# Third expert layer: the mask of the chosen expert's units taken from a comparison on VectorE instead of a TensorE product

## The chip, the cores and the metric

The kernel runs on one core of a Trainium2 chip. A core has five engines that run side by side and wait for each other by semaphores: TensorE (PE, with its weight loads as PEld), VectorE (DVE), ScalarE (ACT), GpSimd (POOL) and SyncE (SP), beside the DMA engines. The metric is the device time of one launch in microseconds; the median of several runs counts.

## The reference

Four pairs of a graph layer and an expert layer work on 3327 nodes of 128 features. The change is in the third expert layer: 32 experts of 32 hidden units each, of which every node uses the one with the largest router logit (the first of them on a tie). As the kernel computes it:

```python
n = layernorm(x)                                   # 3327 x 128
e = argmax(n @ router_w.T + router_b, axis=-1)     # one of 32 experts
x = x + relu(relu(n @ W1[e] + b1[e]) @ W2[e] + b2[e])   # hidden 32
```

## The kernel before, in words

The nodes are padded to 26 tiles of 128. The kernel is a chain of stages; each opens a block in which every engine has its own program, and the engines meet between blocks. The third expert layer is `moe32_layer` (L1954), made of three stages.

The first, `norm_project_stage` (L1975), normalizes the tiles, transposes them into XT (features on partitions) and makes the router logits LG, 32 for each node. It also loads the weights and the matrix SPREAD through SP's queue. SPREAD has a row for each expert: in chunk k it is 1 at the 32 hidden units that are this expert's.

The second, `moe_route_stage` (L1976, defined at L1832) in its mode "argmax", chooses. VectorE runs `choose` (L1821): five instructions over 26 x 32 values per partition (L1825 to L1829), which give the largest logit, the places where it stands, the number of the first of them, and a one-hot row. TensorE then transposes the 26 one-hot tiles, 32 rows each (L1883), and ScalarE copies them as bf16 into OHT, experts on partitions and nodes along the row (L1875), in seven groups.

The third stage computes all 32 experts densely: 32 times 32 hidden units are 1024, eight chunks of 128 units (HT = 8). A turn of the loop takes two tiles, 256 nodes, and there are 13 turns. VectorE first splits the second bias into three bf16 parts (L2029, L2031), clears the end of OHT (L2032) and casts SPREAD to bf16 (L2033), which lets TensorE begin. For chunk k of a turn:

- up: TensorE multiplies W1's chunk with the 256 nodes of XT in float32 into the first half of bank k mod 4 (L1989);
- spread: it multiplies SPREAD's chunk with the nodes' one-hot columns in bf16 into the bank's second half (L1991); the result is 1 where a unit belongs to the node's expert. The semaphore `hidden` counts it;
- relu: ScalarE adds the bias and writes the chunk G0 to SBUF (L2021);
- mask: VectorE multiplies G0 with the second half of the bank and writes G (L2042);
- down: TensorE multiplies the two halves of G with W2's chunk (L2005), adding up over the chunks in two banks.

TensorE's order is written out by hand: up and spread run LAG = 3 chunks ahead of down, and four buffers are in turn. After the eighth down TensorE adds the second bias, chosen by OHT, with six small products (L2010). VectorE waits for them and adds the tile to the nodes (L2046); its masks of the next turn are queued behind this, and TensorE waits for it ahead of the turn's first down (L2002).

The first expert layer has a dense loop too (class `Dense`, L1887 on): up at L1902, gelu on ScalarE at L1932, down at L1919, adding on VectorE at L1949.

Of the kernel before, what the change touches and what calls it, by code (L numbers as in the profile page):

```python
# [21 lines left out]
F32 = mybir.dt.float32  # L22
BF16 = mybir.dt.bfloat16
# [5 lines left out]
ALU = mybir.AluOpType  # L29
# [77 lines left out]
def bcast_last(ap, n):  # L107

    return ap.unsqueeze(2).to_broadcast([ap.shape[0], ap.shape[1], n])
# [1722 lines left out]
def moe_route_stage(nc, K, name, LG, E, W, mode, OHT=None):  # L1832

    ctx, sb, sem = open_stage(nc, name)
    with ctx:
        OH = sb("onehot", [P, 2, T, E], F32)
        REST = sb("rest", [P, T, E], F32)
        S = sb("s", [P, 7, T], F32)  # L1840
        dve, act_in, act_out, pe_in, pe_out = sem("dve"), sem("act_in"), sem("act_out"), sem("pe_in"), sem("pe_out")
        taken = sem("taken")
        groups = [(t, min(4, T - t)) for t in range(0, T, 4)]
        with nc.Block() as block:

            @block.vector
            def _(v):
                link = Link(v, dve)
                if mode == "argmax":
                    choose(nc, K, link, LG[:], E, S[:, 4, :], W[:], S[:, 5, :])  # L1850
                    nc.vector.sem_inc(pe_in, 1)
                    return
                choose(nc, K, link, LG[:], E, S[:, 4, :], OH[:, 0], S[:, 5, :])

                link(nc.vector.scalar_tensor_tensor(REST[:], OH[:, 0], -3e38, LG[:], ALU.mult, ALU.add))
                choose(nc, K, link, REST[:], E, S[:, 6, :], OH[:, 1], S[:, 5, :])
                nc.vector.tensor_tensor(S[:, 0, :], S[:, 6, :], S[:, 4, :], ALU.subtract).then_inc(act_in, 1)
                v.wait_ge(act_out, 1)
                link(nc.vector.tensor_scalar(S[:, 2, :], S[:, 1, :], 1.0, None, ALU.add))
                link(nc.vector.reciprocal(S[:, 2, :], S[:, 2, :]))  # L1860
                link(nc.vector.tensor_tensor(S[:, 3, :], S[:, 1, :], S[:, 2, :], ALU.mult))
                for k in range(2):
                    last = nc.vector.tensor_tensor(OH[:, k], OH[:, k], bcast_last(S[:, 2 + k, :], E), ALU.mult)
                link(last)
                link(nc.vector.tensor_tensor(W[:], OH[:, 0], OH[:, 1], ALU.add))

            @block.scalar
            def _(act):
                if mode == "top2":
                    act.wait_ge(act_in, 1)  # L1870
                    nc.scalar.activation(S[:, 1, :], S[:, 0, :], ACT.Exp).then_inc(act_out, 1)
                else:
                    for g, (t, k) in enumerate(groups):
                        act.wait_ge(pe_out, g + 1)
                        nc.scalar.activation(OHT[:, t * P:(t + k) * P], K.PS[0:E, g, 0:k * P], ACT.Copy).then_inc(taken, 1)  # L1875

            @block.tensor
            def _(pe):
                if mode == "argmax":
                    pe.wait_ge(pe_in, 1)  # L1880
                    for g, (t, k) in enumerate(groups):
                        for j in range(k):
                            last = nc.tensor.transpose(K.PS[0:E, g, j * P:(j + 1) * P], W[:, t + j, :], K.IDENT[:])  # L1883
                        last.then_inc(pe_out, 1)
# [69 lines left out]
def moe32_layer(nc, K, D):  # L1954
# [3 lines left out]
    with ctx:  # L1958
# [8 lines left out]
        SP16 = sb("spread16", [E, HT, P], BF16)  # L1967
        LG = sb("logits", [P, T, E], F32)
        W = sb("onehot", [P, T, E], F32)
# [5 lines left out]
        moe_route_stage(nc, K, "f2r", LG, E, W, "argmax", OHT=OHT)  # L1975
        sems, _, sem = open_stage(nc, "f2m")  # L1976
        with sems:
# [3 lines left out]
            with nc.Block() as block:  # L1981

                @block.tensor
                def _(pe):
                    pe.wait_ge(ready, 1)

                    def up(k, nodes):

                        nc.tensor.matmul(K.PS[:, k % RING, 0:2 * P], W1[:, k * P:(k + 1) * P], K.XT[:, nodes],  # L1989
                                         start=True, stop=True)  # L1990
                        nc.tensor.matmul(K.PS[:, k % RING, 2 * P:4 * P], SP16[:, k, :], OHT[:, nodes],  # L1991
                                         start=True, stop=True).then_inc(hidden, 1)
# [32 lines left out]
                def _(v):  # L2025
# [7 lines left out]
                    nc.vector.tensor_copy(SP16[:], SPREAD[:]).then_inc(ready, 1)  # L2033
# [3 lines left out]
                    with v.Fori(0, T // 2) as c:  # L2037
                        for k in range(HT):
                            v.wait_ge(active, HT * c + k + 1)

                            v.wait_ge(used, HT * c + k + 1)
                            nc.vector.tensor_tensor(G[:, k % RING, :], G0[:, k % RING, :],  # L2042
                                                    K.PS[:, k % RING, 2 * P:4 * P], ALU.mult).then_inc(chosen, 1)
                        v.wait_ge(biased, c + 1)
                        x = K.X[:, bass.ds(2 * c, 2), :]
                        nc.vector.scalar_tensor_tensor(x, K.PS[:, 4:6, 0:P], 0.0, x, ALU.max, ALU.add).then_inc(added, 1)  # L2046
# [894 lines left out]
```

## Time and profile before

| | |
|---|---|
| median of 3 runs | 2227.01 us (2226.69 to 2228.59) |
| the profiled execution | 2222.45 us |
| its span | 2220.4 us |
| TensorE, busy in the span | 1751.2 us (79%) |
| VectorE | 1312.6 us (59%) |
| ScalarE | 1013.9 us (46%) |
| GpSimd | 405.8 us (18%) |
| mean granted TensorE clock | 0.893 |
| first to last mask of the third expert stage | 1712.7 to 1860.8 us |

The shares are means over many stages. What a change in one stage is worth has to be read from that stage. In the rows, times are in microseconds from the start of the span, and a mean or median of one instruction is in ns; PEclk is the granted TensorE clock as a share of 2.4 GHz. Matmul ends are modelled, so starts are compared. A float32 product is recorded as two instructions.

### The profile page before, as it was taken

To read this page: it belongs to the slowest core of one execution; us is meant where nothing else is said; L and a number is where in the kernel's file an instruction comes from. 1 tells how busy PE (TensorE), PEld (TensorE's weight loads), DVE (VectorE), ACT (ScalarE), POOL (GpSimd) and SP (SyncE) were. 2 spreads that over 40 slices of the span, in tenths; PEclk is the share of its full clock that TensorE was granted. 3 is DMA by queue.
4 is the path that set the end of the run, shared out by engine and by line. 5 is a ranking of instruction groups with operands and counts; after the bars stand their busy time and mean duration, and the time that the engine had idled before them with its cause. 6 is when DMAs were issued, how large, how long until landed. Compare 5 with 4: busy or idle time off the path is not lost. (4 is left out here: it accounts for less than half of the span.)

```text
span 2220.4 us, 34982 instructions
## 1 busy us (share of the span) xinstructions
PE 1751.2 (79%) x10750; PEld 1342.1 (60%) x10750; DVE 1312.6 (59%) x3191; ACT 1013.9 (46%) x1189; POOL 405.8 (18%) x434
## 2 busy tenths in 40 slices
PE   4588798898873778499999859913996998899485
PEld 2244455555553667389999847812554665799465
DVE  5644999999987333655666621116224325688455
ACT  2422999999973324333333225402331332655121
POOL 1000000000002625312333332264001001003224
PEclk8799899999985899799999979955996999999788
DMA  2886322222311152791000047710000000301142
GB/s 103 325 312 247 71 55 55 70 66 56 91 52 39 60 159 80 214 289 39 10 12 12 9 122 194 199 47 23 0 0 22 0 0 0 78 11 54 40 113 64
DMA packets 178579, 188.41 MB, mean 85 GB/s; under 512 B 72698, under 2 KB 159467, under 8 KB 174406
## 3 DMA queue, kind: packets, MB, share of 16 engines
q1 hardware_dynamic: 163357, 145.61, 21.6%
q0 software_dynamic: 14576, 39.44, 6.5%
q10 hardware_dynamic: 576, 2.52, 0.3%
q8 instruction: 35, 0.57, 0.1%
q14 instruction: 35, 0.28, 0.0%
HBM read 124.08 MB, written 64.28 MB: 85 GB/s over the span
## 5 line engine op out<-in xcount | busy, mean ns | idle before, releaser
L747 ACT ACTIVATE head_loop_step<-head_loop_scores,head_loop_turn_bigd 128x1664 fp8e4<-128x1664 f32 x240 | 380.0, 1672 | 0.1
L832 PE MATMUL psum<-head_loop_masked,head_loop_parts 128*102 128x512 fp8e4 (+1 forms) x1664 | 334.1, 356 | 52.3 <-DVE head_loop_masked L788 50.0
L832 PEld LDWEIGHTS psum<-head_loop_masked,head_loop_parts 128*102 128x102 bf16 x1664 | 189.1, 132 | 193.2 <-issue 99.7
L788 DVE TENSOR_TENSOR head_loop_masked<-head_loop_step,edge 128x416 uint32<-128x416 uint32 x416 | 228.3, 591 | 7.2 <-ACT head_loop_step L747 6.9
L1236 ACT ACTIVATE cosine_probs<-psum 128x512 f32<-128x512 f32 x169 | 100.9, 597 | 206.5 <-PE psum L1397 205.3
L807 DVE TENSOR_SCALAR head_loop_step<-head_loop_scores,head_loop_negd 128x1664 uint8<-128x1664 f32 x176 | 191.1, 1086 | 0.7 <-DVE head_loop_negd L769 0.7
L1420 PEld LDWEIGHTS psum<-g_x,cosine_masked 128*128 128x128 f32 x1352 | 174.4, 191 | 10.3 <-issue 2.1
L1420 PE MATMUL psum<-g_x,cosine_masked 128*128 128x129 f32 x1352 | 180.3, 276 | 0.0
L1397 PE MATMUL psum<-normed_t,g_qt 128*128 (+1 forms) x684 | 177.0, 382 | 3.7 <-DVEq L1263 3.7
L1270 DVE SCALAR_TENSOR_TENSOR cosine_masked<-edge,cosine_probs 128x512 f32<-128x512 f32 (+1 forms) x169 | 121.0, 716 | 82.7 <-ACT cosine_probs L1236 38.4
L1811 PE MATMUL psum<-g_hp,weighted_weights 128*128 128x129 f32 x1352 | 160.5, 279 | 7.4 <-DVE weighted_weights L1752 7.1
L1811 PEld LDWEIGHTS psum<-g_hp,weighted_weights 128*128 128x128 f32 x1352 | 156.3, 195 | 9.7 <-DVE weighted_weights L1752 9.3
L572 ACT ACTIVATE a_edges<-edge 128x1664 uint16 x52 | 82.6, 1590 | 168.1 <-DVE edge L598 97.9
L586 PE MATMUL psum<-g_xall,a_edges 128*128 128x408 bf16 x676 | 126.8, 345 | 41.1 <-ACT a_edges L572 37.6
L358 PE MATMUL psum<-ident,normed 128*128 128x128 f32 x156 | 33.0, 371 | 139.7 <-DVE normed L291 139.7
L336 POOL TENSOR_TENSOR f0p_moments<-f0p_moments,neg_half 128x8 f32<-128x8 f32 (+2 forms) x8 | 11.5, 1435 | 659.5 <-DVE f0p_moments L279 659.5
L586 PEld LDWEIGHTS psum<-g_xall,a_edges 128*128 128x128 fp8e4 x676 | 63.7, 96 | 103.8 <-issue 49.2
L1397 PEld LDWEIGHTS psum<-normed_t,g_qt 128*128 128x128 f32 x684 | 117.7, 192 | 13.2 <-DVEq L1263 3.9
L1752 DVE SCALAR_TENSOR_TENSOR weighted_weights<-weighted_scaled,weighted_v,edge 128x1024 f32<-128x1024 f32 (+2 forms) x104 | 108.3, 1083 | 29.0 <-ACT weighted_scaled L1637 14.8
L586 PE MATMUL psum<-g_xs,a_edges 128*128 128x387 bf16 x676 | 114.2, 331 | 14.1 <-ACT a_edges L572 14.1
L1637 ACT ACTIVATE weighted_scaled<-g_scores,weighted_u 128x1024 f32<-128x1024 f32 (+2 forms) x104 | 99.0, 984 | 54.8 <-DVE weighted_weights L1752 54.3
L358 PEld LDWEIGHTS psum<-ident,normed 128*128 128x128 f32 x156 | 26.4, 198 | 147.8 <-DVE normed L291 144.4
(432 smaller groups left out, 2936.8 us busy)
## 6 DMA issues: line engine op xcount, KB each, us to landing
normed<-in_adj SPq DMA_DIRECT2D x12, 1664.0 KB, 8.7
g_a<-in_adj SPq DMA_DIRECT2D x11, 1664.0 KB, 8.7
expert_slots<-zero SPq DMA_DIRECT2D x1, 14336.0 KB, 52.9
block_results<-zero SPq DMA_DIRECT2D x1, 14336.0 KB, 52.5
head_loop_scores<-head_scores SPq DMA_DIRECT2D x16, 832.0 KB, 4.6
head_loop_parts<-head_parts SPq DMA_DIRECT2D x16, 663.0 KB, 7.3
head_parts<-g_xall SPq DMA_DIRECT2D x1, 5304.0 KB, 20.0
edge<-in_adj SPq DMA_DIRECT2D x3, 1664.0 KB, 10.3
```

Source lines behind the costliest of these rows:

```text
L586: last = nc.tensor.matmul(K.PS[:, q, 0:n], ED[:, q, j, :].bitcast(FP8), moving(j), start=(j == 0), stop=(j == T - 1))
L747: nc.scalar.activation(ST[:, slot, :].bitcast(FP8), SB[:, q, :], ACT.Sigmoid, bias=BT[:, q, j:j + 1], scale=BIG, saturate=False).then_inc( ...
L788: nc.vector.tensor_tensor(ME[:, (T * q + j) % MRING, :].rearrange("p (t i) -> p t i", i=P).bitcast(U32), ST[:, slot, :].rearrange("p (t i) ...
L807: nc.vector.tensor_scalar(ST[:, (T * q + j) % RING, :], SB[:, q, :], ND[:, j, bass.ds(2 * pair + q, 1)], float(ONE8), ALU.is_ge, ALU.mult) ...
L832: last = nc.tensor.matmul(K.PS[0:C, 4 * q + b, 0:n], XH[:, q, j, :], ME[:, slot, at:at + n].bitcast(FP8), start=(j == 0), stop=(j == T - 1))
L1236: nc.scalar.activation(PB[:, g % RING, :], K.PS[:, g % RING, :], ACT.Exp).then_inc(expd, 1)
L1270: nc.vector.scalar_tensor_tensor(PA[:, g % RING, :].rearrange("p (a n) -> p a n", a=2), K.EDGE[:, bass.ds(2 * c, 2), 2 * g:2 * g + 2, :].r ...
L1397: last = nc.tensor.matmul(K.PS[:, g % RING, :].rearrange("p (a b i) -> p b a i", a=2, b=2)[:, b], QT[:, (2 * g + b) * P:(2 * g + b + 1) * ...
L1420: last = nc.tensor.matmul(K.PS[:, 5 + a, 0:P + 1], PA[:, g % RING, (2 * a + b) * P:(2 * a + b + 1) * P], X1[:, 2 * g + b, :], start=(g == ...
L1637: nc.scalar.activation(TS[:, k % TRING, 0:n], SB[:, cols(g)], ACT.Copy, scale=U[:, j:j + 1])\
L1752: nc.vector.scalar_tensor_tensor(W[:, k % RING, 0:m * P].rearrange("p (t i) -> p t i", i=P), TS[:, k % TRING, 0:m * P].rearrange("p (t i) ...
L1811: last = nc.tensor.matmul(K.PS[:, 3 * (g % 2) + i // 3, (i % 3) * C:(i % 3 + 1) * C], W[:, k % RING, i * P:(i + 1) * P], HP[:, j, 0:C], st ...
```

## The change

The route stage becomes `first_expert_stage`. VectorE stops at the number of the chosen expert (counted from -32 to -1), one for each node. To have these numbers on all partitions, it multiplies the identity with them into 26 diagonal tiles in bf16 (seven instructions), TensorE multiplies a matrix of ones with each group of four (seven products), and ScalarE copies the result to EB, the expert of each node, the same on every partition. GpSimd writes the 32 expert numbers down a column (ROWS), and TensorE multiplies the eight chunks of SPREAD with it; VectorE copies the outcome to EP, the expert of each hidden unit. The one-hot rows OHT, still wanted for the second bias, are now seven comparisons of EB with ROWS on 32 partitions.

In the loop the spread product is gone, and the mask is one VectorE instruction that compares EB with the unit's EP and multiplies with the relu's output. `hidden` is counted by the up product. The cast of SPREAD to bf16 is left out.

```diff
-def moe_route_stage(nc, K, name, LG, E, W, mode, OHT=None):
+def first_expert_stage(nc, K, name, LG, E, EB, OHT, SPREAD, EP):
...
+            @block.gpsimd
+            def _(pool):
+                nc.gpsimd.iota(ROWS[:], pattern=[[1, 1]], base=-E, channel_multiplier=1,
+                               allow_small_or_imprecise_dtypes=True).then_inc(rows_ready, 1)
+                nc.gpsimd.memset(ONE16[:], 1.0).then_inc(rows_ready, 1)
...
+                link(nc.vector.tensor_reduce(S[:, 0, :], LG[:], AX.X, ALU.max))
+                link(nc.vector.tensor_tensor(EQ[:], LG[:], bcast_last(S[:, 0, :], E), ALU.is_equal))
+                link(nc.vector.tensor_tensor(EQ[:], EQ[:], iota, ALU.mult))
+                link(nc.vector.tensor_reduce(S[:, 1, :], EQ[:], AX.X, ALU.min))
+                for t, k in groups:
+                    nc.vector.tensor_tensor(DG[:, t:t + k, :], bcast_mid(K.IDENT[:], k), bcast_last(S[:, 1, t:t + k], P),
+                                            ALU.mult).then_inc(diag_ready, 1)
+                v.wait_ge(units_out, 1)
+                nc.vector.tensor_copy(EP[:], K.PS[:, 7, 0:EP.shape[1]])
+                v.wait_ge(rows_ready, 2)
+                for g, (t, k) in enumerate(groups):
+                    v.wait_ge(taken, g + 1)
+                    nc.vector.tensor_scalar(OHT[:, t * P:(t + k) * P], EB[0:E, t * P:(t + k) * P], ROWS[:], None, ALU.is_equal)
...
+                    nc.scalar.activation(EB[:, t * P:(t + k) * P], K.PS[:, g, 0:k * P], ACT.Copy).then_inc(taken, 1)
...
+                pe.wait_ge(rows_ready, 2)
+                for k in range(EP.shape[1]):
+                    last = nc.tensor.matmul(K.PS[:, 7, k:k + 1], SPREAD[:, k, :], ROWS[:], start=True, stop=True)
+                last.then_inc(units_out, 1)
+                for g, (t, k) in enumerate(groups):
+                    pe.wait_ge(diag_ready, g + 1)
+                    nc.tensor.matmul(K.PS[:, g, 0:k * P], ONE16[:], DG[:, t:t + k, :].rearrange("p t i -> p (t i)"),
+                                     start=True, stop=True).then_inc(spread_out, 1)
...
                         nc.tensor.matmul(K.PS[:, k % RING, 0:2 * P], W1[:, k * P:(k + 1) * P], K.XT[:, nodes],
-                                         start=True, stop=True)
-                        nc.tensor.matmul(K.PS[:, k % RING, 2 * P:4 * P], SP16[:, k, :], OHT[:, nodes],
                                          start=True, stop=True).then_inc(hidden, 1)
...
-                    nc.vector.tensor_copy(SP16[:], SPREAD[:]).then_inc(ready, 1)
+                    nc.vector.sem_inc(ready, 1)
...
-                            nc.vector.tensor_tensor(G[:, k % RING, :], G0[:, k % RING, :],
-                                                    K.PS[:, k % RING, 2 * P:4 * P], ALU.mult).then_inc(chosen, 1)
+                            nc.vector.scalar_tensor_tensor(G[:, k % RING, :], EB[:, bass.ds(2 * P * c, 2 * P)], EP[:, k:k + 1],
+                                                           G0[:, k % RING, :], ALU.is_equal, ALU.mult).then_inc(chosen, 1)
```

## Rows read from the trace of the kernel before

**Rows 1.** Busy time by stretch: PE, PEld, DVE, ACT, POOL; PEclk, DMA share, GB/s.

```profile
1740.00:1760.00 20.00, 19.20 (x107) 12.18 (x106) 7.05 (x18) 6.62 (x14) 0.00 (x0) 1.00 0.00 0
```

**Rows 2.** Groups of instructions, 1708 to 1870 us: busy us, mean ns, idle before.

```profile
L2021 ACT ACTIVATE f_relu<-psum,f_b 128x256 f32<-128x256 f32 x104 | 49.2, 473 | 103.6 <-PE psum L1991 103.6
L2042 DVE TENSOR_TENSOR f_chosen<-f_relu,psum 128x256 f32<-128x256 f32 x104 | 40.6, 419 | 55.4 <-ACT f_relu L2021 53.2 <-issue 2.2
```

**Rows 3.** Order of time, third expert loop: start, duration, engine, line.

```profile
1755.60 0.60 PE L1989 MATMUL psum<-normed_t,f_w 128*128 x2
...
1756.13 0.28 PE L1991 MATMUL psum<-f_oht,f_spread 32*128 x1
...
1756.34 0.71 PE L2005 MATMUL psum<-f_w,f_chosen 128*128 128x128 f32 x4
...
1760.74 0.60 PE L1989 MATMUL psum<-normed_t,f_w 128*128 x2
```

**Rows 4.** Order of time, dense loop of the first expert layer.

```profile
760.13 0.60 PE L1902 MATMUL psum<-normed_t,f_w 128*128 x2
...
760.56 0.61 PE L1919 MATMUL psum<-f_w,f0m_dense_hidden 128*128 128x128 f32 x4
...
760.76 0.47 ACT L1932 ACTIVATE f0m_dense_hidden<-psum,f_b 128x256 f32<-128x256 f32 x1 [0.41 <-PE psum L1902]
...
767.15 0.60 PE L1902 MATMUL psum<-normed_t,f_w 128*128 x2
```

**Rows 5.** Order of time, third expert loop, the start of two turns.

```profile
1751.17 0.70 PE L1989 MATMUL psum<-normed_t,f_w 128*128 x2
1751.39 0.42 DVE L2046 SCALAR_TENSOR_TENSOR nodes<-psum,nodes 128x256 f32 x1 [4.13 <-PE psum L2010]
...
1752.00 1.42 DVE L2042 TENSOR_TENSOR f_chosen<-f_relu,psum 128x256 f32<-128x256 f32 x4 [0.18 <-issue]
...
1752.48 0.71 PE L2005 MATMUL psum<-f_w,f_chosen 128*128 128x128 f32 x4 [0.40 <-DVE f_chosen L2042]
...
1762.56 0.70 PE L1989 MATMUL psum<-normed_t,f_w 128*128 x2
```

**Rows 6.** Groups of VectorE's instructions over the whole span.

```profile
L1949 DVE SCALAR_TENSOR_TENSOR nodes<-psum,f_weights,nodes 128x128 f32 x64 | 19.5, 347 | 43.3 <-PE psum L1919 43.3
...
L1752 DVE SCALAR_TENSOR_TENSOR weighted_weights<-weighted_scaled,weighted_v,edge 128x512 f32<-128x512 f32 x26 | 18.1, 749 | 4.7 <-ACT weighted_scaled L1637 4.4 <-PE psum L1811 0.2
...
L2225 DVE SCALAR_TENSOR_TENSOR nodes<-normed,pair_share,nodes 128x128 f32<-128x128 f32 x42 | 11.6, 347 | 45.2 <-DMA normed_t<-block_results,pair_rows 45.2
...
L1654 DVE TENSOR_SCALAR g_scores<-g_scores 128x512 f32<-128x512 f32 x1 | 0.4, 426 | 0.1
```

**Rows 7.** Order of time, route stage and the start of the loop.

```profile
1700.94 1.02 DVE L1829 TENSOR_TENSOR f_onehot<-iota,f2r_s 128x832 f32<-128x832 f32 x1
...
1706.56 1.43 ACT L1875 ACTIVATE f_oht<-psum 32x512 bf16<-32x512 f32 x3 [0.27 <-PE psum L1883]
...
1709.91 0.68 DVE L2033 CAST f_spread<-f_spread 32x1024 bf16<-32x1024 f32 x1
...
1710.65 1.22 PE L1989 MATMUL psum<-normed_t,f_w 128*128 128x256 f32 x2 [3.32 <-DVE f_spread L2033]
```

**Rows 8.** Busy time by stretch, for the granted clock.

```profile
744.00:746.00 2.00, 2.00 (x15) 1.90 (x15) 0.62 (x2) 0.94 (x3) 1.69 (x2) 0.97 0.19 66
814.00:816.00 2.00, 1.34 (x8) 0.85 (x6) 0.58 (x2) 0.91 (x2) 0.94 (x1) 1.00 0.44 159
...
1720.00:1721.00 1.00, 1.00 (x5) 0.46 (x5) 0.00 (x0) 0.04 (x1) 0.00 (x0) 0.83 0.03 8
```

**Rows 9.** Order of time, start of the dense loop of the first expert layer.

```profile
739.09 2.93 PE L1902 MATMUL psum<-normed_t,f_w 128*128 128x256 f32 x6 [0.51 <-DVE nodes L2191]
...
741.81 1.06 PE L1919 MATMUL psum<-f_w,f0m_dense_hidden 128*128 128x128 f32 x4
...
742.67 1.06 PE L1902 MATMUL psum<-normed_t,f_w 128*128 x2
```

More of the change, by code:

```diff
@@ L1829, in choose @@
     link(nc.vector.tensor_tensor(onehot, iota, bcast_last(first, E), ALU.is_equal))
-def moe_route_stage(nc, K, name, LG, E, W, mode, OHT=None):
+def first_expert_stage(nc, K, name, LG, E, EB, OHT, SPREAD, EP):
     ctx, sb, sem = open_stage(nc, name)
     with ctx:
[L1838 to L1842, printed above, removed]
+        EQ = sb("eq", [P, T, E], F32)
+        S = sb("s", [P, 2, T], F32)
+        DG = sb("diagonals", [P, T, P], BF16)
+        ONE16 = sb("ones16", [P, P], BF16)
+        ROWS = sb("expert_rows", [E, 1], F32)
+        dve, rows_ready, diag_ready, spread_out, taken = (sem("dve"), sem("rows_ready"), sem("diag_ready"), sem("spread_out"),
+                                                          sem("taken"))
+        units_out = sem("units_out")
         groups = [(t, min(4, T - t)) for t in range(0, T, 4)]
         with nc.Block() as block:
+            @block.gpsimd
[3 more added lines that the diff above has]
+                nc.gpsimd.memset(ONE16[:], 1.0).then_inc(rows_ready, 1)
             @block.vector
@@ L1848, in _ @@
                 link = Link(v, dve)
[L1849 to L1863, printed above, removed]
@@ L1864, in _ @@
-                link(last)
-                link(nc.vector.tensor_tensor(W[:], OH[:, 0], OH[:, 1], ALU.add))
+                iota = bcast_mid(K.IOTA[:, 0:E], T)
+                link(nc.vector.tensor_reduce(S[:, 0, :], LG[:], AX.X, ALU.max))
+                link(nc.vector.tensor_tensor(EQ[:], LG[:], bcast_last(S[:, 0, :], E), ALU.is_equal))
+                link(nc.vector.tensor_tensor(EQ[:], EQ[:], iota, ALU.mult))
+                link(nc.vector.tensor_reduce(S[:, 1, :], EQ[:], AX.X, ALU.min))
@@ L1867, in _ @@
             @block.scalar
             def _(act):
[L1869 to L1875, printed above, removed]
+                for g, (t, k) in enumerate(groups):
+                    act.wait_ge(spread_out, g + 1)
+                    nc.scalar.activation(EB[:, t * P:(t + k) * P], K.PS[:, g, 0:k * P], ACT.Copy).then_inc(taken, 1)
@@ L1877, in _ @@
             @block.tensor
             def _(pe):
[L1879 to L1884, printed above, removed]
+                pe.wait_ge(rows_ready, 2)
+                for k in range(EP.shape[1]):
+                    last = nc.tensor.matmul(K.PS[:, 7, k:k + 1], SPREAD[:, k, :], ROWS[:], start=True, stop=True)
@@ L1887 @@
+                last.then_inc(units_out, 1)
+                for g, (t, k) in enumerate(groups):
+                    pe.wait_ge(diag_ready, g + 1)
+                    nc.tensor.matmul(K.PS[:, g, 0:k * P], ONE16[:], DG[:, t:t + k, :].rearrange("p t i -> p (t i)"),
+                                     start=True, stop=True).then_inc(spread_out, 1)
 class Dense:
@@ L1966, in moe32_layer @@
         SPREAD = sb("spread", [E, HT, P], F32)
-        SP16 = sb("spread16", [E, HT, P], BF16)
         LG = sb("logits", [P, T, E], F32)
-        W = sb("onehot", [P, T, E], F32)
+        EB = sb("expert_of_node", [P, NP], F32)
+        EP = sb("expert_of_unit", [P, HT], F32)
         OHT = sb("oht", [E, NP + 2 * P], BF16)
@@ L1974, in moe32_layer @@
         norm_project_stage(nc, K, "f2p", K.R[:, 16:48], E, 4, lambda t, k: LG[:, t:t + k, :], bias=K.BR[:, 16:48], loads=loads)
-        moe_route_stage(nc, K, "f2r", LG, E, W, "argmax", OHT=OHT)
+        first_expert_stage(nc, K, "f2r", LG, E, EB, OHT, SPREAD, EP)
         sems, _, sem = open_stage(nc, "f2m")
```

## The prediction

> **What bounds the kernel now.** I read the busy time by stretch first, then the groups of instructions of the third expert stage, then its order of time. In the loop of that stage TensorE is busy 19.20 of 20 us at a granted clock of 1.00, which is its upper level, 2.4 GHz, while VectorE has 7.05 and ScalarE 6.62 us of work [rows 1]. ScalarE's relu takes 473 ns and VectorE's masking 419 ns, 104 times each, and each sits idle mostly for the engine in front of it [rows 2]. So here TensorE's order of work is the time. One step of it reads: up at 1755.60, spread at 1756.13, down at 1756.34; the fourth up after the first starts at 1760.74 [rows 3]. A step is so 5.14 / 4 = 1.285 us: 0.53 for the up, 0.21 for the spread and 0.54 for the down. The same two products without a spread between them are in this trace too, in the dense loop of the first expert layer: up at 760.13, down at 760.56, and the eighth up after the first at 767.15 [rows 4]. A step there is 7.02 / 8 = 0.878 us, 0.43 for the up and 0.45 for the down. The shapes agree: 256 columns up, two times 128 down, all float32. So the spread costs a step 1.285 - 0.878 = 0.41 us: its own slot of 0.21 and some 0.1 at each side, where TensorE goes over to bf16 and back.
>
> The other thing to see is the turn. There are 13 turns of 8 steps; a turn lasts from the up at 1751.17 to the same up at 1762.56, 11.39 us [rows 5]. At its start TensorE has to wait: VectorE adds the finished tile at 1751.39, masks the first chunk at 1752.00, and only then does the first down start, at 1752.48, 1.31 us after the up [rows 5]. That chain is VectorE's, and the spread that lies in it is covered.
>
> **The change, part by part.** *Steady pairs.* Of the eight spreads of a turn seven stand between a down and an up that follow one another, and leave with 0.41 us each: 2.86 us. The eighth lies in the wait at the start of the turn: nothing.
>
> *The masking.* It becomes one instruction with three inputs, all in SBUF, and a scalar per partition. Such instructions took 347 ns at 128 columns and 749 at 512 [rows 6]; between them, at 256, that gives 0.48 us, against 0.42 now. In the pairs this hides: from an up's start to its relu's start are 0.63 us [rows 4], so relu, mask and a hop of 0.06 end at 0.63 + 0.47 + 0.48 + 0.06 = 1.64 us, and the down that needs it comes three pairs and an up later, 3 x 0.878 + 0.43 = 3.06 us. At the start of the turn it doesn't hide: 0.06 more, and I put 0.05 for the register of the moving address on VectorE (0 to 0.1, as 0.18 us of issue stand there now [rows 5]). Bounds: 0.35, the spacing of the four queued masks in their 1.42 us [rows 5], and 0.75, the 512-column row [rows 6]; I take 0.48, as the nearest rows frame it. VectorE reads SBUF in place of PSUM; a 128-column row from PSUM and one from SBUF took 347 and 347 ns [rows 6], so I count no gain. The Trainium skill, "VectorE: DVE Perf Modes", section on the TRN2 errata, gives a PSUM source 120 cycles and an SBUF one 58; by that an estimated 65 ns would go at each of the thirteen turns, 0.8 us in all, which the two rows do not show.
>
> A full turn is then 11.39 - 2.86 + 0.11 = 8.64 us, and twelve turns gain 12 x 2.75 = 33.0 us.
>
> *The first turn* runs partly at the lower clock, 1.2 GHz. It lasts from 1710.65 [rows 7] to two turns before 1751.17, 1728.39: 17.74 us. The granted clock got over to its upper level at about 1720.2 (0.83 in the microsecond from 1720 [rows 8]), 9.5 us after the loop began. In the dense loop the first up was at 739.09 [rows 9], and the window from 744 shows 0.97 [rows 8], so about 4.9 us. At the lower level an up or a pair of downs takes 0.86 (741.81 to 742.67 [rows 9]), a pair 1.72. After the change four ups and the first down take 5 x 0.86 = 4.3, with the hop 4.5 us. If the clock rises after 4.9 us, 0.23 pairs more are done by then, and 6.77 x 0.878 = 5.9 and the turn's end, 8.64 - 1.42 - 0.45 - 7 x 0.878 = 0.62, follow: 11.4 us, a gain of 6.3. If it rises after 9.5 us, 2.9 pairs are done, and the turn takes 13.7: a gain of 4.0. Were it up from the start, nearly 9 us remain: a gain of 8.7. I take 6.3, as the dense loop's instructions are those that stay.
>
> *The route stage.* VectorE's fifth instruction, at 1700.94 [rows 7], is replaced by seven diagonals (six of 512 columns, one of 256). Queued 256-column products are 0.35 apart [rows 5], and 256 more columns cost (749 - 347) / 384 x 256 = 0.27 [rows 6]: 6 x 0.62 + 0.35 = 4.1, to 1705.0. The copy of the eight unit numbers lies between nothing and the 0.35 of a 128-column row [rows 6]; I take 0.2. Seven comparisons on 32 partitions follow; one input of 512 columns took 426 ns [rows 6], with a scalar some 0.48: 6 x 0.48 + 0.35 = 3.2, to 1708.4. TensorE's seven products and ScalarE's seven copies (1.43 us for three [rows 7]) follow the diagonals 0.62 us apart; behind the last one come a product, under the 0.86 of an up at the lower clock [rows 9], and a copy, to about 1706.4, ahead of the last comparison. POOL's two constants and TensorE's eight one-column products lie beside the four choosing instructions before 1700.94, of 1.02 us each like the fifth [rows 7]; should they be late, VectorE asks for their results only after its diagonals, 4.1 us on. Now the stage ends with ScalarE at 1706.56 + 1.43 = 1707.99 [rows 7]. So it is 0.4 later, between 0.5 earlier (comparisons 0.3 apart) and 2.5 later (comparisons of 0.75, the 512-column row with three inputs [rows 6]). The cast of the spread matrix, 0.68 with its start 0.7 us [rows 7], leaves the way to the first up. Together 0.3 us gained. No DMA is added or moved: the spread matrix is loaded as before, and SP's queue stays.
>
> **Sum:** 33.0 + 6.3 + 0.3 = 39.6 us. The profiled execution took 2222.45 us with a span of 2220.4; it would take 2182.9. The median of the runs is 2227.01, 4.6 above it, and my forecast is against that: **2187.4 us**.
>
> **The rivals.** *Only the slot goes.* If down and up keep their 0.53 and 0.54, for instance because a hop between the weights of two different matrices stays, each pair gains 0.21 [rows 3]: 84 pairs 17.6, the first turn's seven at the lower clock about 2.9, the start 0.3: 20.8 us, to 2206.2. Against it stands the dense loop [rows 4], which changes matrices in the same way. The Trainium skill, "TensorE: Matmul & The Clock Gate", section "Back-to-back issue gap", gives a warm matmul its columns over 2.4 GHz and 2.5 ns, 109 ns for 256 columns; as an estimate 104 of them would be 11.4 us and the time 2215.6. The step in [rows 3] puts already 0.21 on the spread.
>
> *Slower: the clock.* TensorE now stands idle about 0.4 us at the start of a turn [rows 5]; afterwards it is 0.11 for the chain and 0.3 for the spread that no longer fills it more, about 0.8 of 8.64 us. Should the granted clock fall for this, or not rise in the first turn, a pair takes 1.72 and a turn 1.42 + 7 x 1.72 + 2 x 1.09 = 15.6 us, 7.0 more. From 5.7 of the twelve turns on the gain is gone; with all thirteen it is 2187.4 + 12 x 7.0 + 6.3 = 2277.7. For it speaks that the clock rose late here; against it that TensorE kept 1.00 with 1.34 of 2 us busy [rows 8].
>
> *No change: the mask on VectorE becomes the step.* It would have to take 1.28 us at 256 columns, where 512 took 749 ns [rows 6], or the chain of 1.64 us would have to pass 3.06. Then 2227.
>
> **Chances and range.** Forecast 0.86, only the slot 0.08, the clock 0.04, no change 0.02. A measurement of this kernel tells about 0.2%, 4.5 us, from no change; the first two are faster by more than that, so 0.94 faster, 0.02 the same, 0.04 slower. The range takes in the mask's bounds with the register's (twelve turns of -0.18 to +0.32: -2.2 to +3.8), the clock's (-2.4 to +2.3), the route stage's (-0.9 to +2.1) and the runs' spread (-0.3 to +1.6): 2181 to 2197. The rivals outside it hold 0.14.
>
> **What would show it.** Up to up 0.88 us in the steady steps, turns of 8.6 us, the mask near 0.48 us, the first down 1.4 us after its up, the clock up about 5 us after the loop's start, the loop starting within 1 us of 1710.3. A pair of 1.07 shows the first rival right, a granted clock of 0.50 within the loop the second; VectorE without idle time between masks would prove the sum wrong.

## The result, and the profile of the changed kernel

The changed kernel takes **2188.53 us** (median of 4 runs, 2184.55 to 2190.91); the kernel before, run beside it on the same chip, 2227.8 (4 runs, 2226.69 to 2229.8). The ratio is 0.9821, with a 95% interval of 0.9803 to 0.9838. The forecast was 2187.4, the range 2181 to 2197: time and direction were right. The profiled execution took 2187.25 us, with a span of 2185.4.

The two profiled spans differ by 35.0 us only. The changed code doesn't account for all of that: the normalizing stage ahead of it, the same in both kernels, starts at 1669.7 us in the trace before and at 1675.2 after. So I count from there to the first instruction of the stage that follows (L302 in both), and call this the stage time: 1669.7 to 1866.09 before, 196.39 us; 1675.2 to 1833.08 after, 157.88 us. The difference is **38.5 us**, where the sum of the prediction was 39.6; 5.5 us of later start and 2.0 us that the unchanged rest was shorter make the 35.0.

The steady loop, by busy time in one stretch (columns as in [rows 1], to which the row answers):

```profile
1740.00:1760.00 20.00, 18.20 (x126) 16.09 (x126) 9.04 (x20) 8.71 (x20) 0.00 (x0) 1.00 0.00 0
```

In the same 20 us TensorE starts 126 recorded products instead of 107; the clock stays at its upper level, and TensorE now stands idle 1.8 us, at the two starts of a turn that fall in. The groups, which answer to [rows 2]:

```profile
L2007 PE MATMUL psum<-f_w,f_chosen 128*128 128x128 f32 x416 | 64.7, 279 | 10.8 <-DVE f_chosen L2044 10.8
L2044 DVE SCALAR_TENSOR_TENSOR f_chosen<-f_expert_of_node,f_expert_of_unit,f_relu 128x256 f32<-128x256 f32 x104 | 47.2, 483 | 30.4 <-ACT f_relu L2023 25.7 <-issue 4.7
```

The mask takes 483 ns. What is new stands in the first line: the down products wait 10.8 us in all for VectorE, and VectorE's own line has 4.7 us of issue where it had 2.2. In order of time, the end of one turn and the start of the next (answers to [rows 3] and [rows 5]):

```profile
1743.42 0.50 PE L2012 MATMUL psum<-f_b_parts,f_oht 32*128 32x128 bf16 x6
...
1743.86 0.70 PE L1993 MATMUL psum<-normed_t,f_w 128*128 x2
1744.10 0.42 DVE L2048 SCALAR_TENSOR_TENSOR nodes<-psum,nodes 128x256 f32 x1 [2.66 <-PE psum L2012]
...
1744.91 1.67 DVE L2044 SCALAR_TENSOR_TENSOR f_chosen<-f_expert_of_node,f_expert_of_unit,f_relu 128x256 f32<-128x256 f32 x4 [0.39 <-issue]
...
1745.45 0.71 PE L2007 MATMUL psum<-f_w,f_chosen 128*128 128x128 f32 x4 [0.89 <-DVE f_chosen L2044]
...
1745.99 0.60 PE L1993 MATMUL psum<-normed_t,f_w 128*128 x2
...
1746.87 0.60 PE L1993 MATMUL psum<-normed_t,f_w 128*128 x2
```

Up to up is 0.88 us in the pairs. The first down of the turn starts 1.59 us after its up (1745.45 - 1743.86), and the mask stands 0.39 us of issue behind the add. The adds follow one another at 8.81 to 8.84 us, twelve times from 1726.42 to 1832.34. The route stage and the start of the loop, in order of time (answers to [rows 7]):

```profile
1706.46 4.04 DVE L1864 TENSOR_TENSOR f2r_diagonals<-ident,f2r_s 128x512 bf16<-128x512 f32 x7
...
1710.42 0.16 DVE L1867 COPY f_expert_of_unit<-psum 128x8 f32<-128x8 f32 x1
1710.49 2.71 DVE L1871 TENSOR_SCALAR f_oht<-f_expert_of_node,f2r_expert_rows 32x512 bf16<-32x512 f32 x7
...
1715.20 1.22 PE L1993 MATMUL psum<-normed_t,f_w 128*128 128x256 f32 x2 [4.16 <-DVEq L2035]
```

And the granted clock, by stretches of a microsecond (answers to [rows 8]): it reaches its upper level some 4 us after the loop's first up.

```profile
1718.00:1719.00 1.00, 1.00 (x5) 0.82 (x4) 0.63 (x2) 0.47 (x1) 0.00 (x0) 0.50 0.00 0
1719.00:1720.00 1.00, 1.00 (x7) 0.95 (x7) 0.63 (x2) 0.47 (x1) 0.00 (x0) 0.82 0.00 0
```

### The profile page after: what moved, and what is told of

Its sections match the earlier page's. It is cut to its first block and busy times, and to the rows that moved or that the text cites. A ratio compares the mean times of both kernels' runs of the same rounds, so it can differ in the third digit from the quotient of the medians.

```text
span 2185.4 us, 34765 instructions
## 1 busy us (share of the span) xinstructions
PE 1711.3 (78%) x10640; PEld 1340.4 (61%) x10640; DVE 1324.2 (61%) x3204; ACT 1014.4 (46%) x1189; POOL 404.8 (19%) x436
## 5 line engine op out<-in xcount | busy, mean ns | idle before, releaser
L1270 DVE SCALAR_TENSOR_TENSOR cosine_masked<-edge,cosine_probs 128x512 f32<-128x512 f32 (+1 forms) x169 | 121.0, 716 | 83.7 <-ACT cosine_probs L1236 39.6
```

Of the source, the lines that this page charges most:

```text
L1270: nc.vector.scalar_tensor_tensor(PA[:, g % RING, :].rearrange("p (a n) -> p a n", a=2), K.EDGE[:, bass.ds(2 * c, 2), 2 * g:2 * g + 2, :].r ...
```

## The experiments

Two questions stood open. Why did the spread cost 0.41 us in each pair, twice its slot? And why does a turn take 8.83 us, not 8.64? The first five runs ask the first, the next three the second; the last three try what follows from the answers. Stage times are counted as above, each from the one trace of its run. A time of a single run moves by some us with the unchanged stages ahead: in the 13 traces the normalizing stage starts anywhere between 1669.7 and 1680.0 us. From there to the first up the six runs that share the changed stages up to that point agree to 0.03 us.

| kernel | median us (runs) | stage us | turn us | pair us |
|---|---|---|---|---|
| before | 2227.01 (3) | 196.39 | 11.39 | 1.285 |
| after | 2188.53 (4) | 157.88 | 8.83 | 0.878 |
| spread kept | 2227.38 (10) | 199.77 | 11.7 | 1.285 |
| 16 columns, bf16, 32 rows | 2216.26 (1) | 188.71 | 10.98 | 1.19 |
| 16 columns, float32, 32 rows | 2241.54 (1) | 213.03 | 12.44 | 1.40 |
| 16 columns, bf16, 128 rows | 2200.79 (1) | 168.91 | 9.6 | 0.99 |
| before, spread on 128 rows | 2191.72 (4) | 165.54 | 9.32 | 0.99 |
| address that stands still | 2187.39 (4) | 156.56 | 8.71 | 0.878 |
| product with SBUF | 2185.34 (1) | 155.92 | 8.65 | 0.878 |
| product with PSUM | 2187.19 (1) | 155.64 | 8.63 | 0.878 |
| masks first | 2181.1 (5) | 148.0 | 8.02 | 0.878 |
| and bias on 128 rows | 2177.98 (4) | 146.63 | 7.92 | 0.878 |
| and two pairs of banks | 2171.71 (4) | 140.53 | 7.41 | 0.878 |

**The spread product put back.** To the changed kernel:

```diff
+        SP16 = sb("spread16", [E, HT, P], BF16)
...
+                                         start=True, stop=True)
+                        nc.tensor.matmul(K.PS[:, k % RING, 2 * P:4 * P], SP16[:, k, :], OHT[:, nodes],
                                          start=True, stop=True).then_inc(hidden, 1)
...
-                    nc.vector.sem_inc(ready, 1)
+                    nc.vector.tensor_copy(SP16[:], SPREAD[:]).then_inc(ready, 1)
```

> The changed kernel with the bf16 spread product and its cast put back behind every up, counted by hidden as before; nobody reads its result, the mask stays the comparison on VectorE. Theory (the gain is TensorE's: the product's slot and the two changes of type around it): up to up 1.28 us again, a turn of 11.4 + 0.06 + 0.2 = 11.6 to 11.7 us against 8.83, the first turn near 17.7 against 11.0, so about 6.7 + 12 x 2.8 + 0.7 = 41 us over the changed kernel, 2228 to 2231, ratio to the kernel before 1.000 to 1.002. Rival (the gain comes from the mask's move from PSUM to SBUF or from relu being released earlier, TensorE's product being covered): within 8 us of the changed kernel, ratio below 0.987.

The whole gain is gone: ratio to the kernel before 1.0008, interval 0.9992 to 1.0023, and the pair is back at 1.285 us (1764.69 to 1765.97 in order of time):

```profile
1764.69 0.60 PE L1994 MATMUL psum<-normed_t,f_w 128*128 x2
...
1765.22 0.28 PE L1996 MATMUL psum<-f_oht,f_spread 32*128 x1
...
1765.43 0.71 PE L2010 MATMUL psum<-f_w,f_chosen 128*128 128x128 f32 x4
...
1765.97 0.60 PE L1994 MATMUL psum<-normed_t,f_w 128*128 x2
```

So it is the product on TensorE that the change saves, and not, say, VectorE's read of PSUM. The stage is even 3.4 us longer than in the kernel before: in each of the twelve turns behind the first the first down comes 0.29 us later (1.60 us after its up, not 1.31).

**A spread of 16 columns.** The same operands, cut from 256 to 16 columns, into a bank of their own; the cast is kept:

```diff
+                        nc.tensor.matmul(K.PS[:, 7, 0:16], SP16[:, k, :], OHT[:, 0:16], start=True, stop=True)
```

> The changed kernel with a bf16 product of 16 columns instead of 256 behind every up, from the same spread weights into an unused PSUM bank that nobody reads; hidden is counted by the up. Theory (most of the 0.41 us is the change of type at each side and not the columns): 240 columns fewer at 2.4 GHz are 0.10 us, so up to up 1.15 to 1.22 us, a turn near 11.0, some 28 to 33 us over the changed kernel. Rival (the product costs its columns): up to up 0.88 to 0.93 us and at most 6 us over the changed kernel.

Up to up is still 1.19 us (order of time):

```profile
1756.61 0.60 PE L1994 MATMUL psum<-normed_t,f_w 128*128 x2
...
1757.14 0.09 PEld L1996 LDWEIGHTS psum<-f_oht,f_spread 32*128 32x128 bf16 x1 [0.33 <-issue]
...
1757.25 0.71 PE L2009 MATMUL psum<-f_w,f_chosen 128*128 128x128 f32 x4
...
1757.80 0.60 PE L1994 MATMUL psum<-normed_t,f_w 128*128 x2
```

240 columns less save 0.1 us. 0.31 of the 0.41 us are there with hardly a column to compute: something around the product costs three times what its columns cost.

**The same in float32.** This asks whether it is the change of type, as the prediction said.

```diff
+                        nc.tensor.matmul(K.PS[:, 7, 0:16], SPREAD[:, k, :], K.XT[0:E, 0:16], start=True, stop=True)
```

> The changed kernel with a float32 product of 16 columns on 32 rows behind every up, from the float32 spread weights into an unused PSUM bank that nobody reads. Theory (it is the change of type that costs): up to up 0.90 to 1.00 us, a turn below 9.8 us, at most 13 us over the changed kernel. Rival (any third product with weights of its own costs the two changeovers, whatever its type): up to up 1.10 us or more, a turn of 10.5 or more, 20 us or more over the changed kernel.

No type changes within a pair now, and the pair is longer still, 1.40 us (order of time):

```profile
1760.39 0.60 PE L1993 MATMUL psum<-normed_t,f_w 128*128 x2
1760.92 0.29 PEld L1995 LDWEIGHTS psum<-normed_t,f_spread 32*128 32x128 f32 x2 [0.33 <-issue]
...
1761.79 0.38 PE L1993 MATMUL psum<-normed_t,f_w 128*128 x1
```

Two of its turns lasted 14.0 us, as the granted clock was 0.50 from 1771.1 to 1774.5 and from 1859.8 to 1863.2; that is 3.1 us of its stage time, and the others lasted 12.44 to 12.46.

The change of type falls as the cause. The weight load shows another: it starts 0.53 us after the up, as in the bf16 run, where the up takes 0.43. The same is in the trace of the kernel before, in the weight loads, which the prediction's rows leave out (order of time):

```profile
1756.12 0.09 PEld L1991 LDWEIGHTS psum<-f_oht,f_spread 32*128 32x128 bf16 x1 [0.33 <-issue]
...
1756.33 0.52 PEld L2005 LDWEIGHTS psum<-f_w,f_chosen 128*128 128x128 f32 x4
```

Here the load stands 0.52 us behind its up of 1755.60, and the down's load begins with the down itself [rows 3]. Between two products of 128 rows it is otherwise. In the changed kernel the down's weights are loaded 0.22 us after the up's start, while the up runs, and the down starts 0.43 after the up:

```profile
1742.45 0.60 PE L1993 MATMUL psum<-normed_t,f_w 128*128 x2
1742.67 0.63 PEld L2007 LDWEIGHTS psum<-f_w,f_chosen 128*128 128x128 f32 x4
1742.88 0.61 PE L2007 MATMUL psum<-f_w,f_chosen 128*128 128x128 f32 x4
```

This gave a new theory: weights of 32 rows between weights of 128 rows are loaded only when TensorE has run empty, and so are those that follow them.

**16 columns on 128 rows.**

```diff
+        ANY16 = sb("any16", [P, P], BF16)
...
+                        nc.tensor.matmul(K.PS[:, 7, 0:16], ANY16[:], ANY16[:, 0:16], start=True, stop=True)
...
+                    link(nc.vector.memset(ANY16[:], 1.0))
```

> The changed kernel with a bf16 product of 16 columns behind every up as in e4, but on 128 rows (ones) instead of 32; nobody reads it. Theory after e5 (what costs is weights of 32 rows between weights of 128: they are loaded with TensorE empty, before and after): up to up 0.88 to 0.98 us, a turn of 8.8 to 9.6, at most 10 us over the changed kernel. Rival 1 (bf16 between float32 costs) and rival 2 (any third product costs): up to up 1.15 to 1.22 us as in e4, a turn near 11.0, 25 us or more over it.

```profile
1779.82 0.60 PE L1994 MATMUL psum<-normed_t,f_w 128*128 x2
...
1780.04 0.10 PEld L1996 LDWEIGHTS psum<-f_any 128*128 128x128 bf16 x1
1780.25 0.17 PE L1996 MATMUL psum<-f_any 128*128 128x16 bf16 x1
1780.26 0.53 PEld L2009 LDWEIGHTS psum<-f_w,f_chosen 128*128 128x128 f32 x4
...
1780.81 0.60 PE L1994 MATMUL psum<-normed_t,f_w 128*128 x2
```

In order of time the product's weights are loaded 0.22 us after the up's start, under it, and the product follows the up by 0.43. The pair falls from 1.19 to 0.99. The 0.11 that is left, a little more than I expected, stands at the next load: 16 columns are too short to hide it, so the down's weights come at 1780.26, when the product has run. So bf16 between float32 isn't the cause, and a third product as such costs no more than these 0.11.

**The kernel before, its spread filled up with zero rows.** If the theory holds, the kernel before can be had almost as fast without the change:

```diff
+            @block.gpsimd
+            def _(pool):
+                for buf in (OHT, SP16):
+                    for p0, p1 in ((32, 64), (64, 128)):
+                        nc.gpsimd.memset(buf[p0:p1], 0.0).then_inc(cleared, 1)
...
-        SP16 = sb("spread16", [E, HT, P], BF16)
+        SP16 = sb("spread16", [P, HT, P], BF16)
...
-        OHT = sb("oht", [E, NP + 2 * P], BF16)
+        OHT = sb("oht", [P, NP + 2 * P], BF16)
```

> The kernel before with the spread product on 128 rows: OHT and the bf16 spread weights get 96 rows of zeros (written by GpSimd in the route stage), the rest stays. Theory (32 rows between 128 rows cost): up to up 0.878 + 256 columns at 2.4 GHz 0.11 = 0.98 to 1.06 us against 1.285, a turn of 9.1 to 9.8 against 11.39, the time 2196 to 2206, ratio 0.986 to 0.991. Rivals (the change of type, or any third product): up to up 1.25 us or more, ratio 0.998 to 1.002.

It takes 2191.72 us (2190.3 to 2198.83, 4 runs), ratio to the kernel before 0.9852, interval 0.9822 to 0.9881. In order of time:

```profile
1774.69 0.60 PE L1995 MATMUL psum<-normed_t,f_w 128*128 x2
1774.91 0.10 PEld L1997 LDWEIGHTS psum<-f_oht,f_spread 128*128 128x128 bf16 x1
...
1775.13 0.27 PE L1997 MATMUL psum<-f_oht,f_spread 128*128 x1
...
1775.24 0.61 PE L2011 MATMUL psum<-f_w,f_chosen 128*128 128x128 f32 x4
...
1775.68 0.60 PE L1995 MATMUL psum<-normed_t,f_w 128*128 x2
```

Up, spread and down take 0.44, 0.11 and 0.44 us, where the kernel before has 0.53, 0.21 and 0.54 [rows 3]. Four times the rows, a quarter of the spread's cost: of its 0.41 us in a pair 0.11 are columns, and 0.30 came with the 32 rows.

The stage is 30.9 us shorter than in the kernel before and 7.7 longer than in the changed one, so most of the change's 38.5 us could be had by the zeros alone. 24.9 of the 30.9 lie between the first and the last add, 6.1 in the first turn, and the first turn is part of why the time came out under the 2196 to 2206 expected: the granted clock rose 3.0 us after the loop's first up at 1713.61, in the microsecond of this row, and not after 9.7 as in the kernel before [rows 8].

```profile
1716.00:1717.00 1.00, 1.00 (x6) 0.70 (x6) 0.36 (x2) 0.50 (x2) 0.00 (x0) 0.72 0.00 0
```

The other traces agree. In the four kernels with a 32-row product in each pair the clock rose 9.7 us (before), 10.2 (spread kept), 6.8 and 10.9 us (16 columns, bf16 and float32) after the first up; in the nine others after 3.0 to 4.7. So the late rise goes with these products too. What in them delays it isn't shown: TensorE is recorded busy without a break in the kernel before, from 1711 to 1720.

**An address that stands still.** Now the start of a turn. The mask always reads the first two tiles:

```diff
-                            nc.vector.scalar_tensor_tensor(G[:, k % RING, :], EB[:, bass.ds(2 * P * c, 2 * P)], EP[:, k:k + 1],
+                            nc.vector.scalar_tensor_tensor(G[:, k % RING, :], EB[:, 0:2 * P], EP[:, k:k + 1],
```

> The changed kernel with the mask reading the first 256 nodes' expert numbers in every turn (a constant address), so that the masks of the later turns are those of other nodes. Theory (the 0.41 us of issue ahead of a turn's first mask, 0.18 before the change, hold the register work of the moving address): issue back to 0.18 to 0.25, a turn of 8.60 to 8.68 us against 8.83, 2 to 3 us under the changed kernel. Rival (the longer issue belongs to the instruction's form, its scalar per partition and three inputs): issue 0.35 to 0.41, a turn of 8.80 to 8.85, the time of the changed kernel.

```profile
1754.23 0.43 DVE L2048 SCALAR_TENSOR_TENSOR nodes<-psum,nodes 128x256 f32 x1 [2.65 <-PE psum L2012]
...
1754.95 1.28 DVE L2044 SCALAR_TENSOR_TENSOR f_chosen<-f_expert_of_node,f_expert_of_unit,f_relu 128x256 f32<-128x256 f32 x3 [0.29 <-issue]
```

In order of time the issue ahead of the first mask is 0.28 to 0.29 us instead of 0.39 to 0.41, and the turn 0.12 shorter. That is the price of the moving address. The changed kernel's trace has the work that goes: once a turn a register operation of 57 ns at the mask's line, which neither this run nor the kernel before has there (all instructions of the line, not counted as busy):

```profile
L2044 DVEq FUSED_REGOPS  x13: 57/57/57, 1717.0 to 1824.2; - x13
```

Theory (0.18 to 0.25 us of issue) and rival (0.35 to 0.41) both missed: 0.10 more than the 0.18 of [rows 5] remain.

**The mask as a plain product, with an operand in SBUF and with one in PSUM.**

```diff
-                            nc.vector.scalar_tensor_tensor(G[:, k % RING, :], EB[:, bass.ds(2 * P * c, 2 * P)], EP[:, k:k + 1],
-                                                           G0[:, k % RING, :], ALU.is_equal, ALU.mult).then_inc(chosen, 1)
+                            nc.vector.tensor_tensor(G[:, k % RING, :], G0[:, k % RING, :], EB[:, 0:2 * P],
+                                                    ALU.mult).then_inc(chosen, 1)
```

> The changed kernel with the mask replaced by a plain product of the relu's output and a constant stretch of the expert numbers (two inputs, no scalar per partition, constant address), so that no expert is chosen. Theory after e2 (0.13 of the 0.23 us more of issue is the moving address, the rest the instruction's three-input form with its scalar): issue 0.18 to 0.21, mask 0.42, a turn of 8.50 to 8.60 us. Rival (the rest is not of the instruction's form): issue 0.27 to 0.30, a turn of 8.63 to 8.68.

In the other run the last operand is `K.PS[:, k % RING, 0:2 * P]`, the up's product in PSUM.

> The changed kernel with a mask instruction that multiplies the relu's output with the up's product in PSUM, so no expert is chosen; it has the form of the instruction before the change, two inputs of which one is in PSUM, and no moving address. It asks whose the remaining 0.10 us of issue ahead of a turn's first mask is: 0.18 us before the change, 0.28 with either kind of instruction on SBUF operands alone. Theory (it goes with the operand in PSUM, in front of which less is to be fetched): issue 0.18, a turn of about 8.53 us. Rival (it goes with something else of the changed loop, for instance TensorE's shorter order of work): issue 0.28 and a turn of 8.63 to 8.66 us, as with the SBUF product.

The first masks of a turn in order of time, with SBUF:

```profile
1752.64 1.43 DVE L2044 TENSOR_TENSOR f_chosen<-f_relu,f_expert_of_node 128x256 f32<-128x256 f32 x4 [0.28 <-issue]
```

And with PSUM:

```profile
1754.30 1.41 DVE L2044 TENSOR_TENSOR f_chosen<-f_relu,psum 128x256 f32<-128x256 f32 x4 [0.28 <-issue]
```

Both have 0.28 us of issue. So the remaining 0.10 belongs neither to the third input nor to where the operands lie: my second theory fell too. Neither TensorE's order of work nor the missing cast is it, since the run with the spread kept has both and 0.38 to 0.41 us like the changed kernel. What it is stays open. I haven't tried whether the place of the loop in VectorE's program matters; the term is 13 x 0.10 = 1.3 us. The two runs also show that a 256-column product takes the same from PSUM as from SBUF (means 418 and 423 ns).

**Masks first.** Whatever the parts of the issue are, the wait at a turn's start is VectorE's queue: add, issue, mask. The relu outputs of the next turn's first three chunks are ready half a microsecond before the add (in the changed kernel the last of them ends at 1743.55, and the add starts at 1744.10). So the masks of these three chunks go ahead of it:

```diff
+                    for k in range(LAG):
+                        mask(k, 0, 0)
+                    with v.Fori(0, T // 2 - 1) as c:
+                        for k in range(LAG, HT + LAG):
+                            mask(k % HT, c, k // HT)
+                        add(c)
+                    for k in range(LAG, HT):
+                        mask(k, T // 2 - 1, 0)
+                    add(T // 2 - 1)
```

> The changed kernel with VectorE's order turned: the masks of the next turn's first three chunks stand ahead of the add of the finished tile, not behind it (the last turn is written out). Theory (the 1.62 us from a turn's first up to its first down are VectorE's chain of add, issue and mask): the first down then waits for the add alone, 0.24 + 0.42 + 0.06 = 0.7 to 0.8 us after the up, a turn of 7.95 to 8.05 us against 8.83, 9 to 11 us under the changed kernel, ratio to the kernel before 0.976 to 0.980. Rival (the third mask ends too late, and the add waits for it as long as the mask now waits for the add): a turn of 8.5 us or more, at most 4 us under the changed kernel.

2181.1 us (2178.57 to 2181.27, 5 runs), ratio 0.9791, interval 0.9769 to 0.9813. The turn takes 8.02 us, and the stage is 9.9 us shorter than in the changed kernel. In order of time:

```profile
1768.52 0.70 PE L1993 MATMUL psum<-normed_t,f_w 128*128 x2
1768.76 0.42 DVE L2050 SCALAR_TENSOR_TENSOR nodes<-psum,nodes 128x256 f32 x1
...
1769.31 0.71 PE L2007 MATMUL psum<-f_w,f_chosen 128*128 128x128 f32 x4
```

The first down starts 0.79 us after its up instead of 1.59: the masks are out of that path, issue included. What the down waits for now is the add alone.

**And the bias products on 128 rows.** These six products have 32 rows too, one group in each turn. Their weights and operands are filled up with zeros:

```diff
-        BS = sb("b2_parts", [E, 3, P], BF16)
+        BS = sb("b2_parts", [P, 3, P], BF16)
...
-        OHT = sb("oht", [E, NP + 2 * P], BF16)
+        OHT = sb("oht", [P, NP], BF16)
```

> The version with the next turn's first masks ahead of the add, in which the six bias products at a turn's end have their weights (one-hot columns of the nodes) and their bias parts filled up to 128 rows with zeros; the result is the same. In that version the last down of a turn starts 0.54 us before the first bias product, where a down takes 0.44 elsewhere, and the six of 128 columns take 0.44 us until the next up. Theory (weights of 32 rows between weights of 128 rows are loaded only with TensorE empty): 0.1 us goes at each side, the turn falls from 8.02 to about 7.8 us and the time by some 2.5 us, to about 2178.5. Rival (the 0.1 at each side belongs to bfloat16 between float32): the turn stays at 8.02 and the time at 2181.

```profile
1769.49 0.61 PE L2011 MATMUL psum<-f_w,f_chosen 128*128 128x128 f32 x4
...
1769.93 0.50 PE L2016 MATMUL psum<-f_b_parts,f_oht 128*128 128x128 bf16 x6
...
1770.27 0.65 PE L1997 MATMUL psum<-normed_t,f_w 128*128 x2
1770.60 0.42 DVE L2053 SCALAR_TENSOR_TENSOR nodes<-psum,nodes 128x256 f32 x1
...
1771.16 0.71 PE L2011 MATMUL psum<-f_w,f_chosen 128*128 128x128 f32 x4 [0.24 <-DVE nodes L2053]
```

Both sides shrink as the theory says, last down to bias from 0.54 to 0.44 us and bias to next up from 0.44 to 0.34. Yet the turn falls by 0.10 only, to 7.92, where 7.8 was expected. The add follows the first bias product by 0.67 us here and by 0.68 in the run before, and the first down waits for the add. The 0.10 ahead of the bias products brings the add forward; the 0.10 behind them only lets the up start earlier and the down wait longer, 0.89 us after its up instead of 0.79. The stage gains 1.4 us: 1.2 between the first and the last add, and 0.2 ahead of the first up, where this version no longer clears the end of OHT.

**And two pairs of banks**, so that the first down needs the add before the last:

```diff
-                                last = nc.tensor.matmul(K.PS[:, 4 + a, 0:P], G[:, k % RING, a * P:(a + 1) * P], W2[:, k, :],
+                                last = nc.tensor.matmul(K.PS[:, bank + a, 0:P], G[:, k % RING, a * P:(a + 1) * P], W2[:, k, :],
...
+                    with pe.Fori(0, T // 4) as d:
+                        turn(2 * d, 4)
+                        turn(2 * d + 1, 6)
+                    turn(T // 2 - 1, 4)
...
-                    v.sem_inc(added, 1)
+                    v.sem_inc(added, 2)
```

> The same with padded bias products and, beside it, two pairs of banks for the down products in turn, so that the first down of a turn no longer waits for the add of the turn before but for the one ahead of it. Theory (of the 0.79 us from a turn's first up to its first down 0.35 are the wait for the add, since an up takes 0.44): the first down starts about 0.45 us after its up, a turn is 8 x 0.878 + 0.35 = 7.4 us, and the time some 7 to 8 us under that of the version with masks ahead, about 2173.5. Rival (the first down then waits for something else, a mask or its weights, or VectorE's queue runs late): up to first down stays at 0.7 us or more and the turn at that of the padded version, about 7.8 us.

**2171.71 us** (2168.18 to 2175.72, 4 runs), ratio to the kernel before 0.9764, interval 0.9728 to 0.9801. In order of time:

```profile
1766.80 0.65 PE L1997 MATMUL psum<-normed_t,f_w 128*128 x2
...
1767.13 0.42 DVE L2059 SCALAR_TENSOR_TENSOR nodes<-psum,nodes 128x256 f32 x1
1767.28 0.61 PE L2012 MATMUL psum<-f_w,f_chosen 128*128 128x128 f32 x4
...
1774.21 0.65 PE L1997 MATMUL psum<-normed_t,f_w 128*128 x2
```

The first down starts 0.48 us after its up, beside the add, and the turn is 7.41 us. The stage is 7.5 us shorter than with the masks first alone, 6.1 shorter than with the filled-up bias products. TensorE has no idle stretch left in the steady loop (busy 20.00 us of the 20 from 1740), and this version beats both kernels.

## Why the prediction was right, and which step of it was not

**The pairs.** Predicted 0.878 us, measured 0.878, and the spread put back brings 1.285 back. The size of this step, 0.41, came from comparing two loops of the same trace, and it was right. The reason given for it was not: the step said that beyond the slot there is "some 0.1 at each side, where TensorE goes over to bf16 and back". The float32 run has no change of type and a longer pair, and bf16 weights of 128 rows cost 0.11 where those of 32 rows cost 0.41. The prediction's number was safe, since the change takes the whole product away; a change that had only made the spread float32 would have been forecast as a gain, and even with 16 columns the float32 run is slower than the kernel before.

**The rival "only the slot goes"** fell with the pair of 0.878. The Trainium skill, "TensorE: Matmul & The Clock Gate", section "Back-to-back issue gap", gives 109 ns for 256 columns as the gap of a matmul by itself, and says that in a stream of weight loads and matmuls both set the spacing. The prediction's estimate took the first figure alone and came to 2215.6 us. The 0.11 us of the spread on 128 rows agrees with that figure; on 32 rows 0.30 us of the cost weren't columns.

**The turn.** Predicted 8.64, measured 8.83 us: the first down 1.59 us after its up, not 1.42. The mask was right (0.48, measured 0.483). The term that was mis-sized is "0.05 for the register of the moving address (0 to 0.1)": the issue went from 0.18 to 0.39 to 0.41, so some 0.21 more, where 0.05 stood and 0.1 was the bound. 0.12 of that is the address, 0.10 is open. From the first add to the last it is 136.75 us before and 105.92 after: a gain of 30.8, not 33.0.

**The first turn.** Predicted 11.4, measured 10.98 (1715.20 to the next turn's up at 1726.18), as the clock rose after 4.2 us, not 4.9. Up to the first add that is a gain of 6.7, where 6.3 stood. Its rows give slightly other times than it read, 5.0 us for the dense loop and 9.7 for the loop before, which moves the sum by 0.1. To go by the dense loop was right: the late rise went with the 32-row product.

**The route stage and the cast.** From the normalizing stage's start to the first up 40.95 us before and 40.00 after: a gain of 0.95, where 0.3 stood. The diagonals took 4.04 (4.1), the copy 0.16 (0.2); the comparisons 2.71 where 3.2 stood, and there most of the difference lies.

30.8 + 6.7 + 0.95 = 38.5, the measured change of the stage. The errors of -2.2, +0.4 and +0.65 partly cancel, and the median came out 1.1 us above the forecast. That it is so close is in part luck: the four runs alone lie 6.4 us apart.

**The rivals "slower" and "no change"** have nothing for them: once risen in the first turn the granted clock stays at 1.00 to the end of the loop in spite of 1.8 idle us in 20, and VectorE is busy 9.04 of 20 us.

## What to carry to other kernels

A product's cost in a stream is what its neighbours lose, too: compare the spacing of the same neighbours with and without it, and look at where each weight load starts, under the product before or only behind it. In a stream of 128-row weights, a 32-row product is cheaper when it is filled up to 128 rows with zeros (0.11 us a pair here, not 0.41). Where one engine ends a turn and starts the next, put the work of the next turn whose inputs are ready ahead of the one that waits, and ask before shortening a step whether the next one waits for it or for something else.

## What the hardware showed that I had not expected

- Weights of 32 rows between weights of 128 rows were loaded with TensorE empty (0.52 us after the start of an up that takes 0.43), and so were the 128-row weights behind them: some 0.30 us in a bf16 pair of 256 columns (1.285 against 0.99) and 0.20 in one of 16 (1.19 against 0.99, where the short product hides no load either); in float32, whose load is recorded twice, the pair was 1.40. 128-row weights behind 128-row weights were loaded under the running product, bf16 between float32 too. What costs is the change from one to the other: the six bias products, 32 rows each and one behind the other, lost 0.10 us ahead of the first and 0.10 behind the last. The Trainium skill, "TensorE: Matmul & The Clock Gate", section "The mechanism" of its part on packing, says in its list of what overlaps that a weight load overlaps products in flight only where their groups of rows differ. The same section lets a load into a background weight buffer run ahead as well, and no run here shows which buffer a load goes to. Against the sentence of the list stand the traces here, for these shapes: loads overlapped where both covered all rows, and didn't where 32 rows met 128.
- The granted clock rose 6.8 to 10.9 us after the loop's first up in the four kernels with a 32-row product in each pair, and 3.0 to 4.7 us after it in the nine others.
- An address that moves with the loop cost VectorE 0.12 us ahead of the first instruction that uses it, in the issue, not in the instruction (483 ns in both).
